# Adapter, router and LoRA kernel: four first products in a row, and another order of the constant loads

### Which function is being tuned?

```python
y = einsum('bij,bkj->bik', x, weight[ids])         # 8 x (128x512 by 512x512)
q = y[:, 107:127, :].mean(axis=1)
routing = softmax(q @ router_W.T + router_b)       # 8 experts
base = y @ W.T + b                                 # W is 512x512
t = einsum('bsd,erd->bser', y, A)                  # 8 experts x rank 16 = 128 rows
lora = einsum('bser,eor,be->bso', t, B, routing) * 2.0
out = x + base + lora
```

### What does the change do?

The fourth y (batch 3) follows the third directly. Behind it come W's chunk 0 with the first two batches, then A with all four batches as twelve matmuls of 512 columns; there the eight matmuls on y's high part come first and the four on its low part last, each with its own wait. The blocks `az` are loaded and split in the order W0, A, W1, W2, W3: `A_PART` and `W_PART` tell where each lies. W0 and the constants with A are loaded behind the fourth adapter, and the last two W blocks behind batch 4's adapter. ScalarE and VectorE split in the new order; the last W blocks are split later.

```diff
-        az_at = [CONSTS, CONSTS + D, FIRST, SECOND, SECOND + D]
+        az_at = [CONSTS + D, CONSTS, FIRST, SECOND, SECOND + D]
@@ SyncE's loads
             load_wc(2, 0)
-            load_rest(0, rest0, slice(0, CONSTS + D))
             load_wc(2, 1)
             load_x(3)
             load_wc(3, 0)
             load_wc(3, 1)
-            load_rest(1, rest1, slice(CONSTS + D, FIRST))
+            load_rest(0, rest0, slice(CONSTS + D, FIRST))
+            load_rest(1, rest1, slice(0, CONSTS + D))
             load_rest(2, rest2, slice(FIRST, SECOND))
-            load_rest(3, rest3, slice(SECOND, THIRD))
...
                     load_wc(b, 1)
+                    if b == RAW:
+                        load_rest(3, rest3, slice(SECOND, THIRD))
@@ ScalarE
             hi_yT(1)
+            hi_yT(2)
             hi_az(0)
-            hi_yT(2)
             hi_az(1)
+            hi_yT(3)
             hi_az(2)
-            hi_yT(3)
             hi_b()
-            hi_az(3)
-            hi_az(4)
...
             hi_wc(5)
+            hi_az(3)
+            hi_az(4)
@@ VectorE
             lo_yT(1)
+            lo_yT(2)
             lo_az(0)
-            lo_yT(2)
             lo_az(1)
+            lo_yT(3)
+            dve.wait_ge(rest_in[1], 16)
+            router_parts(0)
             lo_az(2)
-            lo_yT(3)
-            dve.wait_ge(rest_in[0], 16)
-            router_parts(0)
             lo_x(4)
+            lo_b()
             logits(0)
-            lo_b()
-            lo_az(3)
             lo_wc(4)
-            lo_az(4)
             lo_x(5)
             lo_wc(5)
+            lo_az(3)
...
             turn(6)
+            lo_az(4)
             lo_tsT(0)
@@ TensorE
-            def project_half(i):
-                pe.wait_ge(yT_lo_ready, 2 * i + 2)
-                return products(0, ps_t[:, half_cols(i)], yT_of(0, half(i)), True, True)
+            def project(g):
+                pe.wait_ge(az_lo_ready, A_PART + 1)
+                pe.wait_ge(yT_hi_ready, G4 * (g + 1))
+                for c in range(C):
+                    for stat in (az_hi, az_lo):
+                        mm(ps_t[:], stat[:, A_PART, c, :], yT_hi[g][:, c].rearrange("p b s -> p (b s)"),
+                           start=(c == 0 and stat is az_hi), stop=False)
+                pe.wait_ge(yT_lo_ready, G4 * (g + 1))
+                for c in range(C):
+                    last = mm(ps_t[:], az_hi[:, A_PART, c, :], yT_lo[g][:, c].rearrange("p b s -> p (b s)"),
+                              start=False, stop=(c == C - 1))
+                last.then_inc(t_done, 1)
...
-            for b in range(RAW - 1):
+            for b in range(RAW):
                 for c in range(C):
                     y_across(b, c)
             pe.wait_ge(az_lo_ready, 1)
-            project_half(0)
-            for c in range(C):
-                y_across(3, c)
-            pe.wait_ge(az_lo_ready, 2)
+            pe.wait_ge(yT_lo_ready, 2)
             base_half(0, 0)
-            project_half(1).then_inc(t_done, 1)
+            project(0)
             pe.wait_ge(ones_ready, 1)
             logits(0)
             base_half(1, 0)
...
-            pe.wait_ge(yT_lo_ready, B)
-            products(0, ps_t[:], yT_of(LAST), True, True).then_inc(t_done, 1)
+            project(LAST)
```

More of the change, by code:

```diff
@@ L38, in adapter_lora_kernel @@
     WARM_UPS = 11
+    A_PART = 1
+    W_PART = [0, 2, 3, 4]
     T = 32
@@ L523, in half_cols @@
                 return slice(N2 * i, N2 * (i + 1))
-            def project_half(i):
-                pe.wait_ge(yT_lo_ready, 2 * i + 2)
-                return products(0, ps_t[:, half_cols(i)], yT_of(0, half(i)), True, True)
+            def project(g):
[10 more added lines that the diff above has]
+                last.then_inc(t_done, 1)
             def base_half(i, c):
-                products(c + 1, ps_o[c][:, half_cols(i)], yT_of(0, half(i)), i == 0, False)
+                products(W_PART[c], ps_o[c][:, half_cols(i)], yT_of(0, half(i)), i == 0, False)
             def base(g, c):
@@ L536, in base @@
                     pe.wait_ge(o_ready[c], g)
-                products(c + 1, ps_o[c][:], yT_of(g), True, False)
+                products(W_PART[c], ps_o[c][:], yT_of(g), True, False)
             def lora_into(bank, batches, c):
@@ L599, in _ @@
             pe.wait_ge(o_ready[C - 1], LAST)
-            products(C, ps_o[C - 1][:, 0:N2], yT_of(LAST, half(0)), True, False)
+            products(W_PART[C - 1], ps_o[C - 1][:, 0:N2], yT_of(LAST, half(0)), True, False)
             lora_into(ps_o[C - 1][:, 0:N2], half(0), C - 1).then_inc(o_done[C - 1], 1)
             pe.wait_ge(y_turned, 3)
-            products(C, ps_y[:, 0:N2], yT_of(LAST, half(1)), True, False)
+            products(W_PART[C - 1], ps_y[:, 0:N2], yT_of(LAST, half(1)), True, False)
             lora_into(ps_y[:, 0:N2], half(1), C - 1).then_inc(last_pair_done, 1)
@@ L634 @@
         "wcT": np.ascontiguousarray(wcT),
-        "rest0": np.concatenate([consts, azT[0]], axis=1),
-        "rest1": azT[1],
+        "rest0": azT[1],
+        "rest1": np.concatenate([consts, azT[0]], axis=1),
         "rest2": np.concatenate([azT[2], bT], axis=1),
```

### What did one profiled run look like?

One profiled execution on the slowest core, in us unless ns is written; L12 is line 12 of the kernel. 1 busy time (PEld: TensorE's weight loads), 2 busy tenths in 40 slices (PEclk: granted clock), 3 DMA queues, 4 the chain that ended last, 5 costly groups with the idle time before them and its releaser, 6 DMA issues.

```text
span 69.4 us, 1034 instructions
## 1 busy us (share of the span) xinstructions
PE 64.5 (93%) x374; PEld 54.3 (78%) x374; DVE 36.2 (52%) x83; ACT 24.1 (35%) x52; POOL 5.3 (8%) x16
## 2 busy tenths in 40 slices
PE   2997988999999999999999999999999999999930
PEld 1333978999999999888888888888788888889920
DVE  1000004035223769999999998591996432047230
ACT  0800002060305888994889903032003450000000
POOL 4000000000000000000060505160000000000000
PEclk9999999999999999999999999999999999999999
DMA  0479899999999999999633050523047500004822
GB/s 0 136 249 371 272 392 387 408 408 418 391 415 409 409 409 411 411 409 413 255 90 76 3 148 0 151 76 76 5 164 265 181 0 9 0 0 156 298 80 76
DMA packets 7494, 15.30 MB, mean 221 GB/s; under 512 B 832, under 2 KB 4032, under 8 KB 7488
## 3 DMA queue, kind: packets, MB, share of 16 engines
q1 hardware_dynamic: 6944, 14.38, 55.2%
q0 software_dynamic: 256, 0.52, 3.0%
q10 hardware_dynamic: 288, 0.33, 1.6%
HBM read 12.08 MB, written 2.10 MB: 204 GB/s over the span
## 4 chain that ended last, share of the span: by engine, by line
PE 81%; DMA 9%; SPq 5%; issue 1%; DVE 1%; DVEq 0%
PE ps_o L512 30%; PE ps_yT L489 11%; DMA wc_raw<-in_wcT_dram 9%; PE ps_t L512 9%; PE ps_o L542 8%; PE ps_y L489 5%; PE ps_y L503 3%; PE ps_y L505 3%; PE ps_y L504 3%; PE ps_yT L503 3%; PE ps_yT L505 3%; PE ps_yT L504 3%; SPq L192 3%; PE ps_y L512 2%; SPq L197 1%
## 5 line engine op out<-in xcount | busy, mean ns | idle before, releaser
L512 PE MATMUL ps_o<-yT_hi,az_hi 128*128 128x512 f32 (+1 forms) x36 | 13.0, 360 | 0.0
L512 PE MATMUL ps_o<-yT_lo,az_hi 128*128 128x512 f32 (+1 forms) x36 | 12.8, 355 | 0.0
L512 PE MATMUL ps_o<-yT_hi,az_lo 128*128 128x512 f32 (+1 forms) x36 | 12.7, 354 | 0.0
L366 DVE TENSOR_TENSOR wc_lo<-wc_raw,wc_hi 128x1024 fp32r<-128x1024 f32 x8 | 9.4, 1218 | 0.0
L292 ACT CAST wc_hi<-wc_raw 128x1024 fp32r<-128x1024 f32 x8 | 8.1, 1045 | 0.6 <-DMA wc_raw<-in_wcT_dram 0.6
L489 PEld LDWEIGHTS ps_y<-xT_raw,wc_raw 128*128 128x128 f32 x64 | 7.3, 192 | 1.1 <-issue 1.1
L424 DVE SCALAR_TENSOR_TENSOR wc_raw<-ps_o,rest_raw,xT_raw 128x512 f32<-128x512 f32 (+1 forms) x8 | 5.4, 714 | 5.0 <-PE ps_o L542 5.0
L489 PE MATMUL ps_y<-xT_raw,wc_raw 128*128 128x128 f32 x64 | 7.5, 276 | 0.4 <-DMA wc_raw<-in_wcT_dram 0.4
L489 PE MATMUL ps_yT<-xT_raw,wc_raw 128*128 128x128 f32 x64 | 7.5, 276 | 0.4 <-DMA wc_raw<-in_wcT_dram 0.4
L489 PEld LDWEIGHTS ps_yT<-xT_raw,wc_raw 128*128 128x128 f32 x64 | 7.3, 192 | 0.6 <-issue 0.6
L179 POOL DMA_DIRECT2D wc_raw<-wc_raw x8 | 4.5, 565 | 40.2 <-DVE wc_raw L385 40.2
(11 more groups left out here) (72 smaller groups left out, 96.7 us busy)
## 6 DMA issues: line engine op xcount, KB each, us to landing
wc_raw<-in_wcT_dram SPq DMA_DIRECT2D x16, 512.0 KB, 12.6
out_dram<-wc_raw SPq DMA_DIRECT2D x7, 256.0 KB, 2.3
rest_raw<-in_rest_dram SPq DMA_DIRECT2D x2, 512.0 KB, 12.4
xT_raw<-in_xT_dram SPq DMA_DIRECT2D x2, 512.0 KB, 14.6
xT_raw<-in_xT_dram SPq DMA_DIRECT2D x3, 256.0 KB, 7.2
wc_raw<-wc_raw SPq DMA_DIRECT2D x8, 64.0 KB, 2.4
wc_raw<-wc_raw POOLq DMA_DIRECT2D x8, 64.0 KB, 2.2
rest_raw<-in_rest_dram SPq DMA_DIRECT2D x1, 278.0 KB, 8.2
```

What stands on the lines that cost most here:

```text
L366: tt(flat(wc_lo[b % 2][:, part_h, :]), flat(wc_raw[:, b, part_h, :]), flat(wc_hi[b % 2][:, part_h, :]).bitcast(F32), ALU.subtract).then_in ...
L512: last = mm(bank, stat[:, n, c, :], yT[mov][:, c].rearrange("p b s -> p (b s)"), start=(start and c == 0 and k == 0), stop=(stop and c == ...
```

### How long did it take before?

| | |
|---|---|
| median of 3 runs | 71.13 us |
| profiled execution | 71.09 us, its span 69.4 us |
| TensorE matmul busy | 64.5 us (93%) |
| VectorE busy | 36.2 us (52%) |
| ScalarE busy | 24.1 us (35%) |
| chain that ended last | PE 81%, DMA 9%, SyncE's sequencer 5% |
| granted TensorE clock | full speed in all of the span |

### What was expected?

The prediction took TensorE to bound the kernel: 71.13 us, less 0.33 for the wider A product, plus 0.1 to 0.2 of new wait, gives about 70.95 us, range 70.5 to 71.5; within 2% had chance 0.95.

### Faster or slower?

New time over old: 0.9954, so close to no change.

The changed kernel takes 70.88 us (median of 22 runs, 70.36 to 72.59) against 71.15 us for the kernel before in the same sessions. The ratio is 0.9954, 95% interval 0.9932 to 0.9977: by 71.15 us that is 0.33 us less, between 0.16 and 0.48. Medians here are of all runs, while the ratios leave out, of both kernels, the slow executions, over 1.5% above the fastest of their kernel; so a ratio can differ a little from the quotient of the medians. The profiled execution shown here took 71.28 us (span 69.5 us); its second y begins at 10.96 us, not at 10.62 as before. From profile to profile of this and the later kernels that start lies between 10.4 and 12.2 us, so stretches are counted from the third y on.

What follows compares the result with a forecast made beforehand.

Steps and rivals of the forecast that it cites:

- the largest term of the sum: First four batches' A product on TensorE: twelve matmuls of 512 columns replace two halves of 256, 0.33 us less.
- the new wait: On TensorE around the fourth y and the moved W block: 0.1 to 0.2 us added to the time.
- TensorE bounds the kernel: From 10.6 us to the end the chain stays on TensorE; only a shorter list or new wait moves the end.
- taking the low part last: Second group's A product may start before the last subtraction ends; TensorE waited only about 0.2 us there; no term given.
- the fourth adapter may keep the fourth y up to 0.3 us: Fourth y starts at 18.00, not 19.42; its adapter's first half lands at about 18.3.
- comes barely in time: Moved W block lands near 20.2, is split near 21.55; the fourth y ends at 21.57 to 21.9.

### Why was the prediction right, and where its reason was wrong?

The forecast was 70.95 us, in a range from 70.5 to 71.5, most likely within 2%. Measured were 70.88 us, a ratio of 0.9954 (0.9932 to 0.9977), so 0.33 us less. The sign and the range held; the largest term of the sum had the wrong cause, and that the total came out is in part luck. The term, 0.33 us for the wider A product, is what its rows did shrink by, but most of it was a wait, and another edit of the same change removed it. With the wide product and all else kept and only the low parts put back in their old place, the kernel took 71.55 us, and nothing was gained. That the measured 0.33 us equals this term is chance too: after the new wait the sum had 0.13 to 0.23 us.

**The main cause.** The products with A no longer wait for the low part of y. Each y is split into a high part (cast by ScalarE) and a low part (subtracted by VectorE). Before, TensorE reached these products while the low part of the newest y was still being subtracted, and its weight loads stood idle for 0.19 us ahead of the second half of the first group's product and for 0.22 us ahead of the second group's. The change puts the eight matmuls that need only the high part first, and the subtraction ends behind them. With this alone put into the kernel before, in both groups, and the order, widths and loads left as they were, the kernel took 70.70 us, a ratio of 0.9965 (0.9932 to 0.9999) to the kernel before; with this alone taken out of the changed kernel it took 71.55 us, 1.0026 (0.9989 to 1.0063). In the trace the first edit shortens the stretch from the third to the fifth y from 15.98 to 15.79 us and that around the second group's A product from 5.73 to 5.67; the second edit, in the changed kernel (15.85 and 5.67), lengthens them to 16.03 and 5.87.

**Right: TensorE bounds the kernel, and only its list or a new wait on it can move the end.** Added up, these two stretches differ from the kernel before by -0.32 to +0.19 us in the seven changed kernels, and each difference lies within the interval of that kernel's time. Before, the chain that ended last is on TensorE from 10.62 to 66.60 us; the last addition and stores come behind it.

**Wrong: "twelve matmuls of 512 columns" instead of two halves are worth 1.42 + 1.67 - 2.76 = 0.33 us.** With the A product put back into two halves of 256 columns the changed kernel took 70.87 us, and its 24 matmuls 2.83 us: the width is worth 0.07 us. The missing 0.26 us was inside the 1.67. That half had the wait for the fourth y's low part at its head, and without it, in the kernel before with the low parts last, the same twelve matmuls took 1.41 us. The chain of waits had given the idle time to the matmul piece; the weight loads' own rows, and a line of the table of waits on y's low part, had it. The prediction read the line of that table that named the second group and missed the one beside it. Rows put the starts of these matmuls 0.1175 us (256 columns) and 0.23 us (512 columns) apart, at the granted clock of full speed, 2.4 GHz.

The Trainium skill, "TensorE: Matmul & The Clock Gate", section "Back-to-back issue gap", gives, for the gap of an isolated matmul at the full clock, the columns divided by 2.4 GHz and 2.5 ns more, and about 131 ns a matmul for a stream of weight loads and matmuls of 512 columns. As an estimate by the first of these, 24 of 109.2 ns against 12 of 215.8 ns would differ by 0.03 us. The measured 0.07 agrees that two halves cost little more than the whole; both distances are 7 to 8% longer here than by the formula, and the 230 ns of this stream of weight loads and matmuls are far from 131, so here the measurement decides.

**Mis-sized: taking the low part last was given no term, as TensorE "waited only about 0.2 us there" in the second group.** It gave 0.06 us in the compared profiles (the stretch around the second group's A product went from 5.73 to 5.67), and against two other kernels with the low part in its old place there (5.81 and 5.87) 0.14 and 0.20 us. With the first group's 0.19 us it is the effect of the kernel that has this edit alone, 0.25 us by the stretches and by the time.

**Partly right: a new wait of 0.1 to 0.2 us.** The forecast was that the fourth adapter may keep the fourth y up to 0.3 us, and that W0, the first block of W, comes barely in time. The fourth y did not wait: it starts 3.57 us behind the third, as one y behind another does. Its lead is small, as counted: with W0's load moved ahead of the third adapter's second half, where the constants with A stood before the change, 256 KB more came first in the queue, and the y had a gap of 0.12 us in its middle. W0 landed near 20.4 us instead of 20.2 and held TensorE by 0.18 us in the profile of the changed kernel; in three other profiles, two with W0's load in the same place and one with it earlier, it held nothing. The term is real in some executions; in how many stays open.

**What the rest of the change is worth.** Beside the low parts' place, the order of the y, the width and the loads together gave about 0.07 us by the profiles: the stretch from the third to the fifth y is 15.79 us in the kernel before with the low parts last, and 15.72 in the changed kernel when W0 comes in time (seen with the fourth x loaded behind W0 and its y computed from the third x). The new order can do for the first group what the low parts' place does: with the A product in two halves and its low parts in their old place there, the changed kernel also had 15.79 us, as the second half comes 1.41 us behind the first and the last low part is done by then. So the two edits don't add up. Joined into one product of 512 columns, which needs all four y at its head, the product waits again unless the low parts are last (16.03 us).

### What carries over to other kernels?

Where an operand is split into a high and a low part and the low one is ready later, put the products that need only the high part first and give each part its own wait; alone, this took about 0.25 us (0.01 to 0.48) from a kernel whose TensorE was 93% busy. A piece of the chain that is longer than its twin with the same matmuls (1.67 against 1.42 us) can hold a wait, as here: compare twins before putting the difference down to the shape, and look at the weight loads' rows for its releaser. Try the parts of a combined change singly, in both directions: here one reordered loop alone gave a gain within the interval of the whole change's, and without it nothing was gained.

### What did the runs show of the hardware that was not expected?

A wait's idle row was not its cost at once. The weight load ahead of the second half of the first group's A product stood idle for 0.19 us, but the half of W0 in front of it and that A half took 1.64 + 1.52 us from start to start, against 1.50 + 1.41 us in the kernel before with the low parts last: 0.25 us more. Of this 0.06 us came back: the next twelve matmuls of 256 columns had their weight loads 114 ns apart instead of 118, both at the full granted clock, so that the stretch from the third to the fifth y differs by the 0.19 us of the idle row. Why the same matmuls ran at two distances stays open. It moves a stretch by nearly the 0.07 us counted for the width, so that figure is no firmer than this.

In the profiles the second y begins between 10.4 and 12.2 us after the span's start, in kernels whose first loads are the same. W0's load in its changed place, too, lands at different times against the third y: its cast starts 5.84 us behind that y in the changed kernel and 5.49 us with the A product in two halves, each waiting for the load; with the low parts in their old place the cast starts 4.26 us behind and finds the load landed. What sets this stays open. It is larger than the change's whole effect, and it is why stretches decided here and single times did not.
